# Two streams of a thirteen-sublayer decoder, set 33 phases apart

### Which function is being tuned?

```python
# x, ctx: (64 sequences, 64 tokens, 128 features)
for sub in (L0_attn, L0_xattn, L0_ffn,    # gated scan, 8 heads, 8 experts with a capacity
            L1_attn, L1_xattn, L1_ffn,    # recurrence over tokens, gated attention, ternary product
            L2_attn, L2_xattn, L2_ffn,    # top-k latent attention, 16 heads, 8 experts
            L3_attn, L3_xattn, L3_ffn):   # 16 heads, 8 heads, 8 experts
    x = x + sub(layernorm(x), ctx, masks)
```

### Which lines change?

Each sublayer is now an object for one stream and one turn. Its program on each engine is a generator that yields at the end of a phase; a sublayer has the same number of phases on every engine. `alternate` takes one phase of stream 0, then one of stream 1, with stream 1 behind by the phases of the first two sublayers, 33 of the 199 of a turn. The loop over turns is unrolled, with no clearing of semaphores and no barrier between turns; loads of the next turn's inputs and the stores are issued by the sublayers that end their use. Three bodies change more: `L0Ffn` runs each expert for one stream, with 80 columns; `L2Ffn` works on three PSUM banks at once, with weights padded from 352 to 384 columns; and ScalarE's table of logarithm and exponential is loaded again right after each use of another function. The phases are: L0Attn 6, L0Xattn 27, L0Ffn 19, L1Attn 32, L1Xattn 14, L1Ffn 4, L2Attn 15, L2Xattn 16, L2Ffn 30, L3Attn 17, L3Xattn 8, L3Ffn 11.

```diff
+LAG = L0Attn.PHASES + L0Xattn.PHASES
+
+def alternate(stream_programs, phases):
+    for i in range(phases + LAG):
+        if i < phases:
+            next(stream_programs[0])
+        if i >= LAG:
+            next(stream_programs[1])
...
-        with nc.Fori(0, turns) as turn:
-            with nc.Block() as block:
...
-                @block.tensor
-                def _(eng):
-                    for u in each_sublayer(eng):
-                        u.pe_program(eng)
...
-            for q in k.sems + [next_in] + ctok_in + mask_in + moe_in:
-                nc.sync.sem_clear(q)
-            nc.all_engine_barrier()
+        jobs = []
+        for s in S:
+            prev, stream = Load(), []
+            for turn in range(turns):
+                for cls in layers:
+                    prev = cls(k, prev, s, turn)
+                    k.jobs[cls, s, turn] = prev
+                    stream.append(prev)
+            jobs.append(stream)
...
+        both = lambda eng, program: alternate([stream(eng, s, program) for s in S], phases)
...
+            @block.tensor
+            def _(eng):
+                both(eng, lambda u: u.pe_program(eng))
```

`L1Attn`, the recurrence, on VectorE; each pair is now a phase of one stream:

```diff
         for j in range(self.PAIRS):
             w = f"t{4 + j % 2}"
-            for s in S:
-                eng.wait_ge(u.pe.sem, u.pe.at(f"vb{j}", s))
...
-            for s in S:
-                eng.wait_ge(u.dve.sem, u.dve.at(f"kv{j}", s))
...
+            eng.wait_ge(u.pe.sem, u.pe.at(f"vb{j}"))
...
+            eng.wait_ge(u.dve.sem, u.dve.at(f"kv{j}"))
+            eng.tensor_tensor_scan(k.b(w, s), k.b("t12", s), k.b(w, s), 0.0, ALU.mult, ALU.add)\
+               .then_inc(u.dve.sem, u.dve.one(f"scan{j}"))
...
+            yield
```

`L0Ffn`, the products of one expert:

```diff
-                for c in range(self.HID):
-                    mm = eng.matmul(k.psum[odd][c // 3][:, c % 3 * 160:(c % 3 + 1) * 160],
-                                    k.weight("l0f_w1")[:, e * 512 + c * 128:e * 512 + (c + 1) * 128],
-                                    self.places()[:, e * 160:(e + 1) * 160], start=True, stop=True)
+        for c in range(self.HID):
+            mm = eng.matmul(k.psum[s][e % 2][:, c * 80:(c + 1) * 80],
+                            k.weight("l0f_w1")[:, e * 512 + c * 128:e * 512 + (c + 1) * 128],
+                            self.places()[:, e * 80:(e + 1) * 80], start=True, stop=True)
```

`L2Ffn`, the order on TensorE and ScalarE:

```diff
+        for e in range(8):
+            self.pe_product(eng, "u", e)
+            yield
+            if e:
+                self.pe_down(eng, e - 1)
+            yield
+            self.pe_product(eng, "v", e)
+            yield
...
+            eng.activation(k.wide(s, 6, 3), self.products(), ACT.Silu).then_inc(u.act.sem, u.act.one(f"silu{e}"))
+            log_and_exp_table(eng)
+            yield
+            yield
+            yield
```

More of the change, by code:

```diff
@@ L162, in per_batch, with idle @@
     return ap.rearrange("p (b t) -> p b t", t=T)
+def idle(phases):
+    for _ in range(phases):
+        yield
 class Norm:
-    PE, DVE, ACT = ("centre", "var"), ("h",), ("sq", "ln+rstd")
+    PE, DVE, ACT = ("centre", "var"), ("h",), ("sq", "ln", "rstd")
     def __init__(self, core, sub, src="x", out="h", banks=(0, 1), work="t1"):
@@ L205, in act @@
     def act(self, eng):
         self.act_squares(eng)
+        yield
         self.act_rstd(eng)
+        yield
+        yield
     def act_squares(self, eng):
[L210 to L213, removed]
+        k, u, s = self.k, self.sub, self.sub.s
+        eng.wait_ge(u.pe.sem, u.pe.at("centre"))
+        eng.activation(k.b(self.rstd, s), self.centred(s), ACT.Square).then_inc(u.act.sem, u.act.one("sq"))
@@ new lines, with output_ready, __init__, input_ready @@
+class Load:
+    def output_ready(self, eng):
+        pass
+class CtxNorm(Sub):
+    PHASES = 0
+    def __init__(self, core, prev, s, turn):
+        super().__init__(core, prev, s, turn)
+        self.pe = self.steps("ctx_pe", Norm.PE)
+        self.act = self.steps("ctx_act", Norm.ACT)
+        self.dve = self.steps("ctx_dve", Norm.DVE)
+        self.norm = Norm(core, self, src="c", out="cn", banks=(2, 3), work="t9")
+    def input_ready(self, eng):
+        self.prev.output_ready(eng)
+        eng.wait_ge(self.k.c_in[self.s], 16 * (self.turn + 1))
+    def output_ready(self, eng):
+        self.prev.output_ready(eng)
+    def pe_program(self, eng):
+        yield from idle(0)
+    act_program = dve_program = pe_program
@@ L281, in act_program @@
     def act_program(self, eng):
-        k, u = self.k, self
+        k, u, s = self.k, self, self.s
         self.norm.act_squares(eng)
         self.prev.norm.act_squares(eng)
[L285 to L291, removed]
@@ L300, in act_program @@
+        yield
+        eng.wait_ge(u.pe.sem, u.pe.at("a"))
+        eng.activation(k.b("t4", s), k.psum[s][1][:], ACT.Sigmoid).then_inc(u.act.sem, u.act.one("sig"))
         log_and_exp_table(eng)
+        yield
+        yield
+        yield
     def dve_program(self, eng):
[L303 to L327, removed]
-               .then_inc(u.dve.sem, u.dve.one("scan", s))
@@ L500, in values, with pe_out @@
+    def pe_out(self, eng, hh):
+        k, u, s = self.k, self, self.s
+        first = 4 * hh
+        eng.wait_ge(u.act.sem, u.act.at(f"outs{first + 3}"))
+        for p in range(4):
+            at = (first + p) * 128
+            mm = eng.matmul(k.psum[s][0][:], k.weight("l0x_wo")[:, at:at + 128], k.b(f"t{5 + p}", s),
+                            start=p == 0, stop=p == 3)
+        mm.then_inc(u.pe.sem, u.pe.one(f"wo{hh}"))
     def values(self, s, j):
@@ L664 @@
+        yield
+    def pool_program(self, eng):
+        k, u, s = self.k, self, self.s
+        u.input_ready(eng)
+        eng.tensor_scalar(k.b("t4", s), k.b("cn", s), k.weight("l0x_ln_c_w"), k.weight("l0x_ln_c_b"),
+                          ALU.mult, ALU.add).then_inc(u.gps.sem, u.gps.one("ctxa"))
+        yield from idle(self.PHASES)
 class Gate:
@@ new lines, in pe @@
+        k, u, s = self.k, self.sub, self.sub.s
+        eng.wait_ge(u.dve.sem, u.dve.at("h"))
+        for t in range(NT):
+            mm = eng.matmul(k.psum[s][3][:, t * 8:t * 8 + 8], k.b("h", s)[:, t * 128:(t + 1) * 128],
+                            k.weight(self.weight), start=True, stop=True)
+        mm.then_inc(u.pe.sem, u.pe.one("logit"))
+    def act(self, eng):
+        u = self.sub
+        eng.wait_ge(u.dve.sem, u.dve.at("gsub"))
+        eng.activation(self.g(0), self.g(0), ACT.Exp).then_inc(u.act.sem, u.act.one("gexp"))
@@ new lines, in __init__ @@
+    def __init__(self, core, prev, s, turn):
+        super().__init__(core, prev, s, turn)
+        n = range(self.E)
+        self.pe = self.steps("l0f_pe", [*Norm.PE, *Gate.PE, "htok", "rank", "gt", "fill", "up0"]
+                             + [a for e in n for a in ([f"up{e + 1}"] if e < 7 else []) + [f"down{e}"]] + ["yt", "comb"])
+        self.act = self.steps("l0f_act", [*Norm.ACT, "htok", *Gate.ACT, "gt", "fill"] + [f"relu{e}" for e in n] + ["yt"])
+        self.dve = self.steps("l0f_dve", [*Norm.DVE, *Gate.DVE, "hot", "disp", "gated"] + [f"y{e}" for e in n] + ["x"])
@@ new lines, in pe_program @@
+        for t in range(NT):
+            mm = eng.transpose(k.psum[s][0][:, t * 128:(t + 1) * 128], k.b("h", s)[:, t * 128:(t + 1) * 128], k.const("ident"))
+        mm.then_inc(u.pe.sem, u.pe.one("htok"))
+        yield
+        yield
+        yield
+        eng.wait_ge(u.dve.sem, u.dve.at("gboth"))
+        eng.matmul(k.psum[s][3][:, 0:32], k.const("earlier"), self.gate.g(7), start=True, stop=True)\
+           .then_inc(u.pe.sem, u.pe.one("rank"))
+        yield
+        eng.wait_ge(u.dve.sem, u.dve.at("gated"))
@@ new lines, in pe_program @@
+        for t in range(NT):
+            mm = eng.transpose(k.psum[s][1][0:80, t * 128:(t + 1) * 128], k.b("t5", s)[:, t * 80:(t + 1) * 80], k.const("ident"))
+        mm.then_inc(u.pe.sem, u.pe.one("gt"))
+        eng.wait_ge(u.act.sem, u.act.at("htok"))
+        for t in range(NT):
+            for b in range(2):
+                rows = slice(b * T, (b + 1) * T)
+                mm = eng.matmul(k.psum[s][2 + b][:, t * 80:(t + 1) * 80], k.b("t6", s, rows)[:, t * 128:(t + 1) * 128],
+                                k.b("t4", s, rows)[:, t * 80:(t + 1) * 80], start=True, stop=True)
@@ new lines, in pe_program @@
+        mm.then_inc(u.pe.sem, u.pe.one("fill"))
+        yield
+        eng.wait_ge(u.act.sem, u.act.at("gt"))
+        self.pe_up(eng, 0)
+        yield
+        for e in range(self.E):
+            if e < self.E - 1:
+                self.pe_up(eng, e + 1)
+            self.pe_down(eng, e)
+            yield
+        eng.wait_ge(u.dve.sem, u.dve.at("y7"))
+        for b in range(NB):
+            mm = eng.transpose(k.psum[s][b // 4][0:80, b % 4 * 128:(b % 4 + 1) * 128], self.results()[:, b * 80:(b + 1) * 80],
+                               k.const("ident"))
@@ L921, with sp_program @@
+    def sp_program(self, eng):
+        k = self.k
+        yield from idle(self.PHASES - 1)
+        if self.s == S[-1]:
```

(271 more changed lines are left out.)

3126 lines of the change are left out of this document (1509 added, 1617 removed).

### What did one profiled run look like?

One profiled execution on the slowest core, in us unless ns is written; L12 is line 12 of the kernel. 1 busy time (PEld: TensorE's weight loads), 2 busy tenths in 40 slices (PEclk: granted clock), 3 DMA queues, 4 the chain that ended last, 5 costly groups with the idle time before them and its releaser, 6 DMA issues. The chain is left out here.

```text
span 3116.7 us, 50928 instructions
## 1 busy us (share of the span) xinstructions
PE 2642.2 (85%) x21402; PEld 1576.6 (51%) x21402; DVE 1600.6 (51%) x3671; ACT 1016.4 (33%) x1885; POOL 148.1 (5%) x116
## 2 busy tenths in 40 slices
PE   6988778999798877899878887789987887779998
PEld 2653345556455334565645533456564553346655
DVE  3328646446333854635633385463563339446355
ACT  3331244224333124422333313442234330344232
POOL 0000201010000020101000002010100000210010
PEclk9988877998797977899889797789888979787988
DMA  4010000000201000000020100000002010000000
GB/s 180 2 58 0 1 2 1 1 1 15 83 2 58 1 1 2 1 1 1 15 83 2 58 0 1 2 1 1 1 18 80 1 58 0 1 2 1 1 1 21
DMA packets 17303, 58.97 MB, mean 19 GB/s; under 512 B 9632, under 2 KB 9760, under 8 KB 15648
## 3 DMA queue, kind: packets, MB, share of 16 engines
q1 hardware_dynamic: 16912, 53.27, 4.9%
q10 hardware_dynamic: 144, 2.22, 0.2%
HBM read 53.38 MB, written 2.10 MB: 18 GB/s over the span
## 5 line engine op out<-in xcount | busy, mean ns | idle before, releaser
L2165 PE MATMUL psum<-h,moe_weights 128*128 128x512 f32 (+1 forms) x768 | 346.2, 609 | 0.0
L2211 DVE TENSOR_TENSOR tmp<-tmp,psum 128x512 f32<-128x512 f32 (+1 forms) x192 | 131.5, 685 | 286.2 <-PE psum L2165 283.7
L2165 PEld LDWEIGHTS psum<-h,moe_weights 128*128 128x128 f32 (+1 forms) x768 | 141.0, 187 | 181.9 <-issue 174.4
L2187 ACT ACTIVATE tmp<-psum 128x512 f32<-128x512 f32 (+1 forms) x192 | 114.3, 595 | 363.4 <-PE psum L2165 357.3
L1974 PE MATMUL psum<-tmp,consts 128*128 128x512 f32 x256 | 135.1, 653 | 64.5 <-DVE tmp L2079 64.5
L2146 PEld LDWEIGHTS psum<-moe_weights,tmp 128*128 128x128 f32 (+1 forms) x1536 | 176.2, 191 | 16.8 <-issue 13.4
L2146 PE MATMUL psum<-moe_weights,tmp 128*128 128x128 f32 (+1 forms) x1536 | 177.1, 275 | 0.0
L2075 DVE TENSOR_TENSOR_SCAN tmp<-tmp 128x512 f32<-128x512 f32 x128 | 149.3, 1207 | 0.0
L188 PE MATMUL psum<-x,consts 128*128 128x512 f32 x176 | 120.0, 809 | 32.0 <-DVE x L337 19.6
L213 ACT ACTIVATE tmp<-psum 128x512 f32<-128x512 f32 x104 | 62.1, 597 | 258.2 <-PE psum L188 258.2
L202 DVE TENSOR_TENSOR h<-psum,tmp 128x512 f32<-128x512 f32 x72 | 49.8, 692 | 175.7 <-ACT tmp L222 175.7
(11 more groups left out here) (368 smaller groups left out, 4759.8 us busy)
## 6 DMA issues: line engine op xcount, KB each, us to landing
moe_weights<-moe_d SPq DMA_DIRECT2D x4, 4356.0 KB, 12.8
moe_weights<-moe_d SPq DMA_DIRECT2D x4, 4120.0 KB, 14.8
tmp<-x_t SPq DMA_DIRECT2D x10, 256.0 KB, 2.7
c<-ctx_t SPq DMA_DIRECT2D x10, 256.0 KB, 2.7
weights<-weights_d SPq DMA_DIRECT2D x1, 2243.0 KB, 17.7
weights<-weights_d ACTq DMA_DIRECT2D x1, 2164.0 KB, 11.4
ctok<-ctx_tok SPq DMA_DIRECT2D x8, 256.0 KB, 10.8
fill<-mask SPq DMA_DIRECT2D x32, 64.0 KB, 8.9
```

The lines of the kernel that those rows point to most:

```text
L2165: eng.matmul(k.psum[s][bank][0:m, :], k.weight(w)[:, e * 352 + c * 128:e * 352 + c * 128 + m], k.b("h", s), start=True, stop=True).then_in ...
L2187: eng.activation(k.b(f"t{7 + i % 2}", s, rows), k.psum[s][0][rows, :], ACT.Silu)\
L2211: eng.tensor_tensor(self.hidden(s, i, rows), k.b(f"t{7 + i % 2}", s, rows), k.psum[s][1][rows, :], ALU.mult).then_inc(u.dve.sem, u.dve.one ...
```

### What were the times without the change?

| what | value |
|---|---|
| time, median of three runs | 3131.42 us (3117.15 to 3139.74) |
| the profiled execution's own time | 3118.37 us |
| its span | 3116.7 us |
| mean granted TensorE clock | 0.867 of full speed |
| instructions | 50928 |

### Faster or slower?

Run time went up by 1.9%.

| what | before | after |
|---|---|---|
| time, median | 3135.58 us (3117.15 to 3141.97) | 3193.2 us (3181.14 to 3200.1) |
| ratio, 95% interval | 1 | 1.0189 (1.0135 to 1.0244) |
| span of the profiled execution | 3116.7 us | 3179.3 us |
| mean granted TensorE clock | 0.867 | 0.899 |

What follows compares the result with a forecast made beforehand. TensorE was taken to bound the kernel, busy for 2642 of 3117 us. The sum was 3118 - 285 (idle) - 90 (clock) + 45 (first expert layer) + 30 (ends), about 2820 us, range 2660 to 2990.

Steps and rivals of the forecast that it cites:

- 60% of TensorE's idle time was to go, -285 us: Whole kernel: with the second stream 33 phases behind, unlike stages meet and 60% of TensorE's idle time goes, -285 us.
- The clock was to give another 90 us: TensorE's clock: a busier TensorE keeps it better; if stretches near 0.6 mostly vanish, another -90 us.
- The first expert layer's products were to cost 45 us more: First expert layer: each stream's own matmuls, 80 columns instead of 160, twice the instructions, about 130 us for two lines, +45.
- Table loads were to cost nothing: ScalarE: loads of 1.28 us each grow to about 200, but two thirds of its time is free, so nothing.
- The ends were to cost 30 us: Both ends, where one stream runs alone for 33 phases: 30 us added for waits that nothing fills.
- The way to the slower side: Strict turns let unequal pairs hold back both streams: 829 steps of 3.8 us, about 3200 us; slower by over 1%, chance 0.12.

### Why was the prediction wrong?

The main cause of the 58 us is the rewrite into phases of one stream, with the unrolled loop that belongs to it: with the lag set to 0 and all else as changed, the kernel took 3371.8 us, 240 us more than before. The lag of 33 phases brings 179 us of that back, and the rest, some 60 us, is what was measured. At a lag of 0 nearly all of the loss lies in two sublayers at a low clock: the products of the first expert layer took TensorE 242 us instead of 87, and the three main matmul lines of the 16-head attention 412 instead of 284. At the lag of 33 these are back at 135 and 308 us, and other costs are left. Two of them are together larger than the whole loss. Without its table loads (and the functions that need them) the changed kernel took 3101.1 us. With the second expert layer's SiLU and gating done bank by bank, in three pieces, and nothing left out, it took 3115.9 us, 0.5% under the kernel before. With both it took 3034.0 us, 3.5% under it; but the kernel before keeps its functions and its own 34 loads, so this last is no like comparison.

The whole profiled runs, with TensorE's busy time split matmul by matmul by the clock that was granted during each:

| us | before | lag 33 | lag 0 | lag 33, no loads, gating in pieces |
|---|---|---|---|---|
| TensorE idle | 474 | 436 | 421 | 330 |
| lost to the clock | 338 | 287 | 562 | 251 |
| work at full clock | 2304 | 2456 | 2382 | 2450 |
| span | 3117 | 3179 | 3365 | 3030 |

The prediction put -255 us on idle time (-285, and +30 for the ends), -90 on the clock and +45 on work. The change gave -38, -51 and +152. The steps, one by one:

- **60% of TensorE's idle time was to go, -285 us.** This step failed most: idle time fell by 38 us, from 474 to 436. The prediction took the change, but for the first expert layer, for a new order of the same work. The long waits mostly went, the longest of them 9.4 us each in the top-k attention; but the new bodies brought short ones. The second expert layer, where TensorE had been busy for whole 20 us stretches, now waits 46.7 us for a gating of 1536 columns that holds all three banks of the next product. The 16-head attention waits 86 us for ScalarE, where the lines that answer to these had 15.5 us; without the table loads 59 of the 86 are left, and what makes those was not tried. With the pieces and without the loads, 145 us of idle time are gone over the whole run, 31% (in a turn 43%, from 115 to 65 us), against the 60% that the prediction took.
- **The clock was to give another 90 us.** Right in kind, and the lag's true gain, but mostly spent. The clock cost 338 us before, 562 at a lag of 0 and 287 at the lag of 33: the lag wins 275, of which the rewrite by itself had lost 223, and 51 are left. The reason given, that a busier TensorE keeps its clock better, does not hold by itself: in a turn at a lag of 0 it was busy for 88% of the time at a mean clock of 0.82, before the change for 85% at 0.87.
- **The first expert layer's products were to cost 45 us more.** The size of the work was right: its two lines went from 87.2 to 134.7 us. Leaving out half of its hidden units took 57 us from these lines and 41 us from the time.
- **Table loads were to cost nothing, as ScalarE has two thirds of its time free.** Wrong: 208 loads of 1.28 us fewer brought 92 us. A share of free time does not say what stands behind a load. In the trace a load that follows a SiLU at once holds up the other stream's activation by 1.3 us, and one of TensorE's waits for ScalarE fell from 36.0 to 15.6 us without the loads. With both streams in the same sublayer the same loads cost 30 to 39 us. The Trainium skill, on the page "ScalarE: Activation LUTs", section "Rules for kernel authors", says to group functions by table set and to finish one set before switching; the runs bear this out, at 0.44 us for each load of the lagged kernel. The Trainium skill, on the page "ScalarE: Activation LUTs", section "What ACT_TABLE_LOAD costs", puts a load at about 1283 ns, which the trace shows exactly, and a switch with its drain at 2.66 us; no drain is seen here, where the load starts 0.02 us after the SiLU's end and the next activation 0.01 us after the load's.
- **The ends were to cost 30 us.** Likely too small. One stream is alone for 89 us at the start and 95 at the end, the last at a clock of 0.63; these are 66 of the 398 stream-phases of a turn of 770 us, which would be 128 us at the steady pace, so the ends cost about 56 us. This is worked out from the trace; no run changed the lag without changing the pairs.
- **The way to the slower side: strict turns, with a table load and a gated activation in the chain, 3.8 us a step, about 3200 us.** This is what happened, at 3193 us, and two of the causes that it names, the load and the gated activation, are shown by the runs. The nearness of the number is in part luck: 829 steps of 3.8 us make 3150 us, and the measured pace is 3.85. It was given a chance of 0.12, and in the sum its table loads stood at nothing and its gating not at all.
- **Not in the sum at all: work of TensorE beside the first expert layer.** The work at full clock rose by 152 us, of which that layer explains 43 (115 to 157). The matmuls of the other sublayers are as many as before. The second expert layer's wider padding is not the cause: its work is 507 us before and 508 at a lag of 0. Half of the rise, 78 us, is there at a lag of 0, and 74 us more come with the lag, for the same instructions. Why matmuls take more busy time when the streams alternate in small groups was not tried and stays open.

### What carries over to other kernels?

A reordering that needs every stage to be rewritten is two changes: time the rewrite with the old order first (here a lag of 0, +240 us), as the gain of the order (179 us) can be real and still lose. When unlike stages are laid side by side, look at each queue that they come to share: one stage's table load can then be a wait of the other stage (92 us here), whatever the engine's share of free time. And cut an operation that hands over several buffers at once into pieces where its consumer can start on the first (77 us here).

### What did the runs show of the hardware?

TensorE can be busy by the records nearly throughout and be granted little clock: with both streams in the first expert layer, on 80 columns each, it was busy for 75.9 of 85 us, its weight loads for 70.8, and the mean granted clock was 0.58, close to the lower of its two levels (1.2 of 2.4 GHz); with both streams' tokens in one tile, 160 columns, it was busy for 39.7 of 49 us, at 0.83. The 16-head attention, with the same matmuls in another order, had 0.80 before and 0.61 in the kernel with a lag of 0, which made 53.2 us of busy time into 69.3. What in these matmuls lowers the clock is not shown. The lag raised it in such stretches: where one stream is in the first expert layer and the other in the first attention and cross-attention, the clock was

```profile
890.00:955.00 65.00, 56.17 (x502) 38.76 (x500) 25.12 (x64) 30.94 (x70) 0.77 (x1) 0.92 0.02 5
```

that is 0.92, with TensorE busy for 56.2 of 65 us.
